# Two sequences' projections beside the first FFN, the last sequence's path beside the second, other gating batches, own buffers for the final fetches

## The diff under test

Twelve scattered pieces of FFN1 now do sequence 0's combine, normalization, projection, rotation and turns, and sequence 1's up to its turned normalized rows. Of sequence 0's 44 maxima 11 run before the attention, 33 beside its own scores. FFN2 takes a first table of seven blocks, full already with sequences 0 to 6, and a second one (16 jobs) made beside them; sequence 7's path runs beside those first blocks. `yb` has three buffers; `u`, `na`, `nT` move out of `h`. The front gates sequences (0), (1, 2), (3, 4), (5, 6, 7), scatters three sequences before the normalizing scales of 5 to 7, and scales the residuals after the table. FFN weights are issued ahead of rows. In FFN2 only sequence 0 is fetched early, and 1 to 7 follow into buffers of their own.

```diff
-BATCHES = ((0,), (1, 2), (3, 4, 5), (6, 7))
+BATCHES = ((0,), (1, 2), (3, 4), (5, 6, 7))
+EARLY = SEQS - 1
+TABLES = ((0, EXPERTS, LATER), (1, 0, EARLY), (1, EARLY, JOBS - EARLY))
+YB = 3
+def first_blocks_at(k):
+    def until(k):
+        return min(NMAX + k * NMAX // 5 if k <= 5 else 2 * NMAX + (k - 5) * NMAX // 8, GROUPS * NMAX)
+    return range(until(k), until(k + 1))
...
@@ sync @@
             def fetch(f, s, jobs):
-                wait(sp, combined, n - 1)
+                if f == 0:
+                    wait(sp, combined, n - 1)
...
+                else:
+                    for k in (1, 2):
+                        sp.wait_ge(scattered[k], scatters_done(1, k) - (16 * TILES * CHOICES if k == 2 else 0))
...
+                    if j + 2 < JOBS:
+                        weights(j + 2)
                     if j + 3 < JOBS:
                         rows(j + 3)
-                    if j + 2 < JOBS:
-                        weights(j + 2)
...
             ffn(0)
             blank_blocks()
             for s in range(2, SEQS):
                 fetch(0, s, JOBS)
             ffn(1)
-            for s in range(2, SEQS):
+            for s in range(1, SEQS):
                 fetch(1, s, JOBS)
@@ gpsimd @@
-            scatter(0, 0)
+            for s in range(3):
+                scatter(0, s)
             for s in range(5, SEQS):
                 norm_scale("z0", s)
-            for s in range(1, SEQS):
+            for s in range(3, SEQS):
                 scatter(0, s)
...
+            for J in range(JOBS):
+                return_rows(J)
+                if J == 10:
+                    norm_scale("a", 0)
+                if J == 13:
+                    rotate(0)
+                if J == 19:
+                    norm_scale("a", 1)
+            rotate(1)
...
+            for j in range(JOBS):
+                return_rows(JOBS + j)
+                if j == 1:
+                    res_scale(SEQS - 1)
+                    make_res(SEQS - 1)
+                if j == 3:
+                    scatter(1, SEQS - 1)
@@ vector @@
+            def prepare(j, c):          # called in FFN1 after chunk c of block j
+                if (j, c) == (11, 1):
+                    combine(0, 0)
+                if (j, c) == (11, 3):
+                    statistics("a", 0)
+                if (j, c) == (15, 1):
+                    rotate(0)
+                if (j, c) == (16, 1):
+                    stack(0, True)
...
+            def end_attention(j, c):    # the same in FFN2
+                s = SEQS - 1
+                if (j, c) == (0, 2):
+                    divide(s, 3)
+                if (j, c) == (1, 3):
+                    add_attention(s)
+                    statistics("z1", s)
+                if (j, c) == (3, 2):
+                    choose_again(s)
+                if (j, c) == (4, 2):
+                    number_again(s)
...
+                if (j, c) == (5, 3):
+                    make_table(2)
...
             front(0)
+            front(1)
             front_statistics(range(5, SEQS))
-            front(1)
-            front_res_scale()
+            front(2)
...
-            take_maxes(0, range(GROUPS * NMAX))
             rotate(1)
             stack(1, True)
+            take_maxes(0, range(NMAX))
             stack(1, False)
...
                 for k in range(STEPS):
+                    if t == 0:
+                        take_maxes(0, first_blocks_at(k))
                     if nxt < SEQS:
-                        take_maxes(nxt, blocks_at(k))
+                        take_maxes(nxt, blocks_at(t, k))
                     if k == 1 and nx2 < SEQS:
                         combine(0, nx2)
@@ tensor @@
+                    if k == 25 and nxt == SEQS:
+                        pe.wait_ge(max_taken, SEQS * GROUPS * NMAX)
+                        count_tokens(1, 1, SEQS - 1)
...
+                    if k == 29 and nxt == SEQS:
+                        list_jobs(1)
...
-            turn_u(t, 3)
-            turn_o(t)
-            project_o(t)
-            turn_z(t)
-            make_logits(t)
-            make_ranks(t)
```

More of the change, by code:

```diff
@@ L62, with blocks_at, until, max_order @@
 MAX_FIRST, MAX_STEPS = 4, 26
[L65 to L69, removed]
+KEYS_AT, QUERIES_AT = 0, (2, 6, 8, 10)
+FIRST_KEYS_AT, FIRST_QUERIES_AT = 3, (4, 6, 14, 22)
+def blocks_at(t, k):
+    first, steps = (MAX_FIRST, MAX_STEPS) if t > 0 else (MAX_FIRST + 5, MAX_STEPS - 5)
+    def until(k):
+        return min(max(0, (k - first) * GROUPS * NMAX // steps), GROUPS * NMAX)
+    return range(until(k), until(k + 1))
+def first_blocks_at(k):
+    def until(k):
+        return min(NMAX + k * NMAX // 5 if k <= 5 else 2 * NMAX + (k - 5) * NMAX // 8, GROUPS * NMAX)
+    return range(until(k), until(k + 1))
+def max_order():
+    order = [(0, n) for n in range(NMAX)]
+    for t in range(SEQS):
+        for k in range(STEPS):
+            if t == 0:
+                order.extend((0, n) for n in first_blocks_at(k))
+            if t + 1 < SEQS:
+                order.extend((t + 1, n) for n in blocks_at(t, k))
+    return {block: n for n, block in enumerate(order)}
 def misc_order():
@@ L83, in misc_order @@
     order.append(("q2T0", 0))
+    order.extend([("kT", 1), ("qT0", 1), ("q2T1", 0), ("qT1", 1)])
     for t in range(SEQS):
         last, nxt, nx2 = t - 1, t + 1, t + 2
[L86 to L89, removed]
+        if t > 0:
+            order.extend((name, s) for name, s in (
+                ("kT", nxt), ("qT0", nxt), ("uT3", last), ("q2T1", t), ("qT1", nxt), ("aT", last),
+                ("qT2", nxt), ("y", last), ("qT3", nxt)) if s < SEQS)
+        late = 1 if t == 0 else -1
+        for name, s in (("uT0", t), ("nT", nx2), ("q2T2", t), ("qT2", late), ("qkv0", nx2), ("qkv1", nx2),
+                        ("zT", last), ("uT1", t), ("logits", last), ("q2T3", t), ("qT3", late),
+                        ("rank", last)):
             if 0 <= s < SEQS:
                 order.append((name, s))
+        order.append(("uT2", t))
+        if nxt < SEQS:
+            order.append(("q2T0", nxt))
     order.extend((name, SEQS - 1) for name in ("uT3", "aT", "y", "zT", "logits", "rank"))
-    order.extend((name, SEQS) for name in ("counts", "before", "table"))
     return {use: n for n, use in enumerate(order)}
 MISC = misc_order()
+MAX_PLACE = max_order()
 def build(nc, x, wq, wk, wv, wo, gamma, beta, Wg, W1, b1, W2, b2,
@@ L199, in build, with y_bank, got_of @@
         aoT = yb[:, 1].rearrange("p i d -> p (i d)")
+        mask_f = h[:, 3, 0:2 * P].rearrange("p (n k) -> p n k", n=2)
+        spare_got = [probs[:].rearrange("p a h s -> p (a h s)")[:, k * S * CHOICES:(k + 1) * S * CHOICES]
+                     for k in range(4)]
+        spare_got += [aug[:].rearrange("p a i h c -> p (a i h c)")[:, k * S * CHOICES:(k + 1) * S * CHOICES]
+                      for k in range(2)]
+        def y_bank(J):
+            return Y_BANK + (J + J // JOBS) % 2
+        def got_of(f, s):
+            if f == 0 or s < 2:
+                return got[:, s % 2]
+            return spare_got[s - 2].rearrange("p (i c d) -> p i c d", i=TILES, c=CHOICES)
         arrived = probs[:].rearrange("p a h s -> p (a h) s")
@@ L251, in build @@
         gathered = [sem(f"gathered{k}") for k in range(2)]
+        gathered_again = [sem(f"gathered_again{s}") for s in range(SEQS)]
         combined = sem("combined")
@@ L256, in build @@
         xg_loaded = [sem(f"xg_loaded{k}") for k in range(XG)]
-        y_stored = [sem(f"y_stored{k}") for k in range(2)]
+        y_stored = [sem(f"y_stored{k}") for k in range(YB)]
         xt_full = sem("xt_full")
@@ L276, in build @@
         max_taken = sem("max_taken")
-        max_split = sem("max_split")
+        max_split = [sem(f"max_split{k}") for k in range(2)]
         scores_full = sem("scores_full")
@@ L374, in fetch, with entry @@
+                sp.dma_start(got_of(f, s).rearrange("p i c d -> p (i c d)"),
                              ybuf[f][size * s:size * (s + 1)].rearrange("(p r) d -> p (r d)", p=P))\
-                  .then_inc(gathered[s % 2], 16)
+                  .then_inc(gathered_again[s] if f else gathered[s % 2], 16)
             def ffn(f):
+                def entry(j):
+                    for part, (of, first, count) in enumerate(TABLES):
+                        if of == f and first <= j < first + count:
+                            if j == first:
+                                sp.wait_ge(table_ready, part + 1)
+                            return part, j - first
+                    return None
@@ L392, in rows @@
+                    if f == 1 and j == EARLY:
+                        for k in range(3):
+                            sp.wait_ge(scattered[k], scatters_done(1, k))
+                    if found is None:
+                        load_rows(f * JOBS + j, block_of(f, j * (REGION // S)))
                         return
-                    if j == EXPERTS:
-                        sp.wait_ge(table_ready, f + 1)
```

(148 more changed lines are left out.)

293 lines of the change are left out of this document (138 added, 155 removed).

## What the kernel has to compute

```python
x = x + 0.5 * _L0_ffn_ref(_layernorm(x), gamma, beta, Wg, W1, b1, W2, b2)
x = x + _L0_attn_ref(_layernorm(x), wq, wk, wv, wo)   # 16 heads of 8, 4 KV heads, rotary, causal softmax
x = x + 0.5 * _L0_ffn_ref(_layernorm(x), gamma, beta, Wg, W1, b1, W2, b2)
...
def _L0_ffn_ref(x, ...):
    xn = layernorm(x) * gamma + beta
    combine, idx = top2_of_softmax(xn @ Wg.T)          # two experts per token
    for w1, b1e, w2, b2e, g in experts:
        acc = acc + g * (gelu(xn @ w1 + b1e) @ w2 + b2e)
    return x + acc
```

## Where the time went without the edit

| What | us |
|---|---|
| Profiled execution | 1128.35, span 1126.5 |
| FFN1: first turn of rows, last return of rows (chain of waits) | 138.48, 303.74 |
| Two output projections in mid-attention (chain of waits) | 457.47 and 529.03 |
| Output projections of sequences 5, 6, 7 (chain of waits) | 816.51, 872.28, 904.63 |
| FFN2: first turn of rows (chain of waits), last turn of results (timeline) | 935.81, 1091.28 |
| Front: first and second group of scatters start on POOL (timeline) | 27.09, 55.79 |
| Front: last DMA of the scatters (chain of waits) | 129.70 for 5.89 |
| PE, DVE, ACT, POOL busy | 849.0, 646.6, 556.8, 424.7 |

### Its profile

One profiled execution on the slowest core, in us unless ns is written; L12 is line 12 of the kernel. 1 busy time (PEld: TensorE's weight loads), 2 busy tenths in 40 slices (PEclk: granted clock), 3 DMA queues, 4 the chain that ended last, 5 costly groups with the idle time before them and its releaser, 6 DMA issues.

```text
span 1126.5 us, 15790 instructions
## 1 busy us (share of the span) xinstructions
PE 849.0 (75%) x5175; PEld 590.0 (52%) x5205; DVE 646.6 (57%) x1702; ACT 556.8 (49%) x1005; POOL 424.7 (38%) x451
## 2 busy tenths in 40 slices
PE   4331099999468888888788787887989826999970
PEld 4331078888334554545445455454555425888850
DVE  4262067777546566575565755756464224777774
ACT  5351067777320555636455464543645615777750
POOL 4477646677510100121230222301212341667670
PEclk9999999999755699999999999998999957999995
DMA  6069847777980000000030000000000003777725
GB/s 168 20 192 275 256 151 250 259 233 232 373 291 1 19 1 19 1 10 30 1 113 1 6 15 1 20 1 1 20 1 21 13 19 141 232 250 258 236 94 176
DMA packets 54100, 124.00 MB, mean 110 GB/s; under 512 B 11279, under 2 KB 24476, under 8 KB 47106
## 3 DMA queue, kind: packets, MB, share of 16 engines
q1 hardware_dynamic: 38000, 103.40, 28.0%
q0 software_dynamic: 9984, 16.96, 4.7%
q10 hardware_dynamic: 6034, 2.62, 0.9%
HBM read 75.80 MB, written 50.79 MB: 112 GB/s over the span
## 4 chain that ended last, share of the span: by engine, by line
PE 45%; issue 15%; POOL 12%; DVE 12%; DMA 8%; ACT 7%; ACTq 1%; POOLq 0%; DVEq 0%; SPq 0%
PE psum L1158 8%; PE psum L1309 8%; PE psum L1285 7%; PE psum L1297 6%; DMA ybuf<-yb,goes 6%; POOL ybuf L468 6%; POOL xbuf L459 5%; DVE negmax L994 3%; PE psum L1300 2%; PE psum L1287 2%; PE psum L1170 2%; PE psum L1212 1%; ACT kT L605 1%; ACT probs L645 1%; PE psum L1213 1%
## 5 line engine op out<-in xcount | busy, mean ns | idle before, releaser
L994 DVE TENSOR_REDUCE negmax<-psum 128x1 f32<-128x384 f32 (+3 forms) x352 | 214.1, 638 | 196.3 <-PE psum L1287 129.1
L468 POOL DMA_INDIRECT ybuf<-yb,goes x184 | 201.2, 1093 | 127.6 <-DVE yb L946 75.3
L645 ACT ACTIVATE probs<-psum 128x1024 f32<-128x1024 f32 (+3 forms) x256 | 176.5, 705 | 132.0 <-PE psum L1300 131.6
L1285 PE MATMUL psum<-kT,qT 128*128 128x512 f32 (+1 forms) x352 | 166.5, 512 | 28.2 <-DVE negmax L994 24.1
L941 DVE TENSOR_TENSOR h_lo<-h,h_hi 128x512 fp32r<-128x512 f32 x184 | 124.9, 692 | 47.8 <-ACT h L662 46.1
L1297 PE MATMUL psum<-q2T,kT 128*128 128x256 f32 (+3 forms) x512 | 148.3, 374 | 5.0 <-ACT probs L645 4.2
L662 ACT ACTIVATE h<-psum,wr 128x512 f32<-128x512 f32 x184 | 126.4, 687 | 28.9 <-PE psum L1214 28.6
L459 POOL DMA_INDIRECT xbuf<-z,pos x64 | 63.1, 985 | 152.4 <-DVE pos L865 135.3
L1309 PE MATMUL psum<-probs,v 128*32 128x512 f32 (+3 forms) x1024 | 102.9, 475 | 10.7 <-ACT h L638 9.4
L1158 PE MATMUL psum<-ident,aug 128*128 128x128 f32 x320 | 58.1, 311 | 53.4 <-ACT aug L571 20.2
L1285 PEld LDWEIGHTS psum<-kT,qT 128*128 128x128 f32 x352 | 74.0, 210 | 40.7 <-DVE negmax L994 35.8
(11 more groups left out here) (170 smaller groups left out, 1422.6 us busy)
## 6 DMA issues: line engine op xcount, KB each, us to landing
wr<-wsplit SPq DMA_DIRECT2D x46, 1026.5 KB, 5.8
xbuf<-blank SPq DMA_DIRECT2D x74, 260.0 KB, 4.4
xg<-xbuf SPq DMA_DIRECT2D x46, 260.0 KB, 5.2
wsplit<-wr SPq DMA_DIRECT2D x8, 1024.0 KB, 10.1
got<-ybuf SPq DMA_DIRECT2D x16, 512.0 KB, 4.1
probs<-L_ffn_W SPq DMA_DIRECT2D x16, 256.0 KB, 7.2
ybuf<-yb,goes POOLq DMA_INDIRECT x184
X<-L_attn_x SPq DMA_DIRECT2D x8, 256.0 KB, 4.9
```

The source lines that it names most:

```text
L468: pool.indirect_dma_start(ybuf[f], bass.IndirectOffsetOnAxis(ap=goes[:, J % IDS, i:i + 1], axis=0), yb[:, J % 2, i], None, bounds_check=TO ...
L645: act.activation(probs[:, j % 2, 2 * pair:2 * pair + 2, 0:n], psum[:, b:b + 2, 0:n], ACT.Exp, scale=SCALE).then_inc(exp_done, 1)
L994: dve.tensor_reduce(negmax[:, tile, h0:h0 + len(heads)], src, AX_X, ALU.max, negate=True)\
L1285: mm(o, qT[:, g, tile * P:(tile + 1) * P], kT[:, s % 2, heads[0]:heads[-1] + 1, 0:cols], start=True, stop=False)
```

## Measured

The edit cost 2.0% of the run time.

The changed kernel takes 1154.29 us (median of four, 1149.29 to 1156.59) against 1130.12 us before: ratio 1.020, 95% interval 1.0156 to 1.0243. It is slower where 1073 us were forecast. The profiled execution took 1149.29 us, span 1147.1; it is the fastest of the four, so the traces show 20.6 us of the loss and the medians 24.2. In the rows PE is TensorE, DVE VectorE, ACT ScalarE, POOL GpSimd and SP SyncE, which issues most of the transfers.

What follows compares the result with a forecast made beforehand. The prediction took two low-work stretches on the path, before sequence 0's scores and before FFN2, as the time to save: net 39 and 18 us, front and tail about nothing, so 1130 - 39 - 18 = 1073 us, range 1050 to 1098.

Steps and rivals of the forecast that it cites:

- the two shortened stretches: FFN1 to sequence 0's scores (304 to 384 us) and sequence 7's path before FFN2 (897 to 937); net savings 39 and 18 us.
- The front was counted as nothing: Before FFN1: scatters end some 10 us sooner, but later weights may set the start; no gain or loss counted.
- The prediction's suspicion: In the front, residual scaling now ahead of the later weights on ScalarE, so those weights may set the start; no size.
- the forecast's balance: In the front, scatters ending some 10 us sooner set against later weights behind the residual scaling: nothing counted.
- FFN2 pays about 5 us of PE work and 5 us at the hand-over: In FFN2, 5 us for sequence 7's path on PE, 5 from block 6 to 7, whose rows wait for the second table.
- The start of FFN2: After the last scores: FFN2 starts some 10 us behind them instead of 39, saving 28 us.
- About 18 us should stay: Between FFN1 and scores: last rows' return, sequence 1's projection and rotation, 11 maxima remain; scores start some 62 us sooner.
- I charge 4: In FFN1: turns and projections add about 6 us of PE work, the third result buffer gives some back; net 4 us.
- The charge of 19 us for the 33 maxima: Beside sequence 0's scores: 33 maxima at 638 ns add 21 us to VectorE; 19 us charged.
- The way to be slower: In-order engines wait inside FFN blocks, sequence 2's fetch delays maxima, clock stays 0.50: about 70 us more, 1143 us; slower 0.03.

## Looking back

### Why the prediction was wrong

The kernel became 2.0% slower where 5% faster was forecast. Two pieces of the change each cost about as much as the whole slowdown. The first, a loss with nothing in return, is a swap in the front: POOL's normalizing scales of sequences 5 to 7 were put behind 16 more row scatters. With that swap alone undone the kernel took 1135.67 us, 1.0014 of before, instead of 1.020. The second is the last sequence's path threaded through FFN2's first blocks: with it alone run ahead of them the ratio was 1.0014 as well, and with both undone 0.9866. The forecast gain did not appear because the moved work cost about as much in its new places as it had cost alone. The forecast had the two shortened stretches give 90 us (62 and 28) and the stages that took their work in grow by 33 (4, 19 and 10); the stretches gave 77.4 us, and those stages, FFN1, sequence 0's scores and FFN2, grew by 76.0.

**The front was counted as nothing; it cost 16.7 us.** The prediction saw earlier scatters on one side and later weights on the other and let them cancel. The scatters did not end earlier: the last was issued at 131.2 us instead of 129.7. The scales that two batches' ranks hung on moved from 37 to 57.7 us, VectorE stood 37.88 us for those ranks, and the table, the residual scaling, the last weights and the later scatters followed. FFN1 began at 155.2 instead of 138.5 us. The prediction's suspicion named the residual scaling on ScalarE. It does stand on the path, ahead of the last weights, but its place is not what lost the time: with the scales moved back and the residual scaling left where the change put it, FFN1 began at 140.7 us. In that run the scatters were issued by 115.5 us and still gained nothing, so there the forecast's balance held. The page PSUM — Partial Sum Buffer of the Trainium skill, section Engine vs sequencer instructions, says that the queues of ScalarE, VectorE and GpSimdE are strictly first in, first out. The trace agrees: three scales of under 2 us each waited behind 16 scatters of 1.26 us, and VectorE's weights, ready to be rounded, stood behind the ranks.

**"FFN2 pays about 5 us of PE work and 5 us at the hand-over" failed; it paid 26.9.** The last sequence's path was priced by PE's busy time and one short wait, as if FFN2 had only to make room for it. But it is a chain over five engines, and each step now waited for its place between the chunks of a block. From output projection to the next rows turned it took 53 us instead of 31. It began 16 us into the seven early blocks, which without it take 44 us, so they could not cover it: PE worked 50 of 69 us there and stood 7.51 us at the hand-over to block 7. The last of the waits was an order on POOL: the places of the sequence's rows were known at 976 us, and its scatter, put behind the return of four blocks' rows, began at 985. With the path run alone ahead of FFN2, and all else as changed, FFN2 fell from 183.1 to 155.8 us, began 11 us later, and the kernel took 1136.91 us, 1.0014 of before. Against that run PE was busy 163.5 instead of 152.7 us in FFN2, at a granted clock of 0.93 instead of 0.98, and idle 20.3 instead of 3.7: the PE work was 11 us where 5 were forecast, and the waits 17 where 5 were.

**The start of FFN2 came as forecast, its gain did not.** FFN2 was to start 10 us after the scores and did so 10.9 us after the last exponential (920.1 to 931.0). But the forecast counted 39 us for the kernel before, from 897 us on, where the scores still ran; from its last exponential, at 900.8, to FFN2's first turn went 35.1. So the gap shrank by 24 us, not 28, and the stretch from sequence 6's output projection by 23.3. What sets the start now is the scatter of sequence 6, issued until 921.6 us; rows could be read only at 928.

**"About 18 us should stay" between FFN1 and the scores failed in size; 24.8 stayed.** So the scores began 54.1 us sooner and not 62. PE stood 7.27 us there, because the change put sequence 0's maxima behind sequence 1's rotation on VectorE, and that waited for POOL.

**"I charge 4" for the pieces put into FFN1 failed; FFN1 grew by 18.4.** The pieces (sequence 0 from its combine to its turned queries, sequence 1 up to its normalized rows) cost 22, and the rest of the change gave some back: with them run behind FFN1 its length fell from 178.2 to 155.8 us, 4.0 less than the 159.8 before, where the last copy waited 6.06 us for one of the two result buffers. The pieces' PE work was put at 6 us; PE was busy 9.4 us more with them (162.4 against 153.0) and idle 13 us more (16.5 against 3.5). The largest single stall is of the same kind as in FFN2: VectorE waited 4.09 us for a fetch issued only at 230.8 us, one block before, then did 2.31 us of combine, and PE stood 5.67 us. This hiding still pays: the pieces alone cost 34 us between FFN1 and the scores, and the kernel then took 1167.68 us, 1.0298 of before.

**The charge of 19 us for the 33 maxima failed in size; it is 28.** VectorE time (33 x 638 ns = 21 us) was taken for the price. They also need PE, which in the kernel before was busy 69 of 76 us in that stretch. With all 44 ahead of the scores PE was busy 18.8 us less beside the scores and idle 9.2 us less, some 3 us of it a wait for sequence 2's fetch. The kernel took 1147.3 us then, 1.0162 of before, not to be told from the change: ahead the 33 cost 26.7 us, beside the scores 28.0, so they were moved for nothing.

**The way to be slower was named, and given 3 in 100.** In-order engines waiting for each other inside the blocks was the right mechanism for FFN1 and FFN2; that it would strike in the front too was not foreseen. The fetch of sequence 2, behind the 64 stores that blank FFN2's row blocks, was a small part: with the fetch issued first, its 5.26 us wait went, that stretch became 3 us shorter, and the total, 1153.05 us, was not to be told from the change's. The clock did not stay at half either; it was 0.75 over sequence 0's first 30 us and 0.85 over the early blocks.

**What stays open.** From sequence 0's output projection to sequence 6's the change took 6.9 us more for the same work, and so did every version of it that was run (420.6 to 424.7 us against 414.8). The granted clock is lower there, as the last section shows; why it is lower is not settled. Only part of the 34 us of the pieces alone was followed step by step. Whether the residual scaling ahead of the table, with the scales left late, would start FFN1 as early was not run.

Of the changes, the pieces in FFN1 and the first table pay, and the front's swap and the threaded path do not. The first table was not run by itself, but with the path alone FFN2 began 51.4 us after sequence 6's output projection, against 63.6 before. With the swap and the threading both undone the kernel took 1114.55 us, 0.9866 of before (0.985 to 0.9883).

### What to carry to other kernels

Price work that moves beside other work by its chain, not by its busy time: count the engines that it crosses, and compare the stretched chain with the work that is left to cover it when it begins (here 53 us against the 28 left of 44). The page Perfetto Trace Analysis of the Trainium skill, section Optimization Strategy, says that interleaving regimes with different limits may help. Here it paid for the pieces in FFN1, whose results no block needed (34 us for 22), and not for a chain that the next blocks waited for (11 us for 27). And when an operation is moved up on one engine, look at what it is moved ahead of, and who waits for that.

### What the runs showed that I had not expected

The same mid-attention work is granted less clock for a while in the changed kernel than in the one before, though nothing was moved into or out of these sequences' attention. Windows cut at output projections, from sequence 1's to sequence 2's before, then after, and from sequence 3's to sequence 4's after:

```profile
528.96:600.59 71.63, 59.32 (x438) 36.64 (x438) 44.67 (x125) 36.02 (x68) 16.64 (x20) 0.95 0.13 45
```

```profile
541.68:617.16 75.48, 63.43 (x439) 38.23 (x439) 44.84 (x126) 35.93 (x67) 16.63 (x20) 0.89 0.05 15
690.30:761.94 71.64, 59.30 (x438) 36.68 (x438) 44.68 (x125) 35.91 (x67) 16.61 (x20) 0.95 0.03 8
```

PE has 438 or 439 matmul records in each and is idle 12 us in each. The clock, a mean over the two levels of 1.2 and 2.4 GHz, is 0.89 in the slow one and 0.95 in the others, and PE is busy 4.1 us longer. Two sequences later the changed kernel is back at 0.95 and 71.6 us. So the lower clock accounts for the loss, and what brings it about stays open.
